# A graph network on one core: the node stages in parts of 16 down to 4 blocks, and the result stored by 112 and 15 partitions

## The chip, the cores and the metric

One Trainium2 chip, one of its cores. The metric is the time of one execution on the device, in microseconds (us); lower is better. The kernel before takes 9264.43 us (median of three runs, 9264.26 to 9265.6).

## What is computed

Four layers of a graph network over 12500 nodes with 64 features and 212500 edges that are sorted by their target node. Each adds its result to the node features and normalises them (`_layernorm` over 64 features).

```python
x = _layernorm(x + _L0_gnn_ref(x, src, dst))            # sum of neighbours, weighted by degrees
x = _layernorm(x + _L1_gnn_ref(x, edge_index, ...))     # attention, softmax per node; an inner layernorm
x = _layernorm(x + _L2_gnn_ref(x, edge_index, W, ...))  # sum of neighbours @ W + b, batch norm, relu
x = _layernorm(x + _L3_gnn_ref(x, node_vec1, ...))      # queries, keys, values, softmax per node, @ W_proj

# the batch norm of the third layer: its mean and variance run over all nodes
h = (x + agg) @ W + b
mu, var = jnp.mean(h, axis=0), jnp.var(h, axis=0)
h = jax.nn.relu(gamma * (h - mu) * jax.lax.rsqrt(var + BN_EPS) + beta)
```

The third layer's stage also computes the tables of the fourth (queries and two products of x with 64 x 64 matrices).

## The kernel before, in words

Each layer is an edge stage, a short carry stage and a node stage. An edge stage walks the sorted edges with the nodes' rows gathered by indirect DMAs of GpSimd, and leaves running sums in DRAM (`run_sum`, `run_softmax`). The node stages are what the change touches: `first_nodes_phase`, `attention_nodes_phase`, `batchnorm_phase` and `result_phase`, below stages one to four.

Nodes lie as 128 partitions by 98 blocks (`BLKS`): partition p holds nodes 98 p to 98 p + 97. Since 12500 is 127 x 98 + 54, the last partition has 54 real nodes (`REAL`). A block is thus one node per partition, 64 features each. The blocks are cut into seven parts of 14 (`PARTS`, `PBLK`), that is seven pairs (`PPAIR`).

What each node stage does:

- GpSimd gathers the finished sums, one indirect DMA per block, in the order of the blocks (`gather_nodes`, L876). A semaphore per part counts them.
- VectorE waits for a part's semaphore and works on the part. A small helper `step` makes it wait for each of its own results. `Norm` (L903 to L931) is the layernorm: in two halves of a part, mean, difference, then ScalarE's square, a reduction, ScalarE's root, a reciprocal and a product.
- `NodeProduct` (L945 to L980) multiplies a part by a weight matrix, two blocks at a time: TensorE transposes up to four pairs, ScalarE copies them to SBUF, TensorE multiplies into one of four PSUM banks, and VectorE evacuates pair by pair (`finish`). A fifth pair waits until a bank is free. VectorE takes the product of a part one round later: the round of part p does the first work on p, then evacuates p - 1.
- SyncE stores a part as soon as it is complete.

Stage one has one Norm and one product; behind its 98 gathers GpSimd's queue holds 98 scatters of a small table (`scatter_nodes`, L886), in the parts' order, each part after VectorE's word. Stage two has two Norms and no product. Stage three has two passes, since batch norm needs all nodes: the first takes the product and lets TensorE sum y and its square over the partitions (`total_of`, L1463, in runs of seven blocks at most), then come the statistics (L1517 to L1530), then the second pass: three passes over the part (L1535 to L1537), a Norm, the product with a 64 x 192 matrix (evacuated at L1449 and L1450), three more passes (L1544 to L1546), stores, and 98 scatters. Stage four prepares the softmax's quotient (L1917 to L1925), takes the product, adds (L1930), has a Norm, and stores the result: `out` has 12500 rows, so the first 127 partitions go in one DMA (L1892) and the last partition's rows in another (L1898). The next stage starts when all engines have come to a barrier behind the last store or scatter.

Of the kernel before, what the change touches and what calls it, by code (L numbers as in the profile page):

```python
# [13 lines left out]

# [10 lines left out]
ALU = mybir.AluOpType  # L25
# [12 lines left out]
PARTS = 7  # L38
PBLK = BLKS // PARTS
PPAIR = PBLK // 2  # L40
PAIRS = BLKS // 2
REAL = NODES - (P - 1) * BLKS
# [826 lines left out]
def blocks_of(part):  # L869
    return slice(part * PBLK, (part + 1) * PBLK)  # L870


def gather_nodes(pool, g, table, acc, sems):

    for b in range(BLKS):
        pool.indirect_dma_start(out=acc[:, b, :], out_offset=None, in_=table[:, :],  # L876
                                in_offset=bass.IndirectOffsetOnAxis(ap=g["lastrow"][:, b:b + 1], axis=0)
                                ).then_inc(sems[b // PBLK], 16)


def scatter_nodes(pool, g, table, rows, ready, sem):

    for b in range(BLKS):
# [6 lines left out]
def halves(part):  # L890

    return [slice(part * PBLK, part * PBLK + PPAIR), slice(part * PBLK + PPAIR, (part + 1) * PBLK)]


class Norm:
# [3 lines left out]
    def __init__(self, nc, m, g, name, x, sq, stat):  # L899
        self.nc, self.g, self.x, self.sq, self.stat = nc, g, x, sq, stat  # L900
        self.s_diff, self.s_sq, self.s_var, self.s_std = (m.sem(name + n) for n in ("diff", "sq", "var", "std"))

    def dve(self, dve, step, part, ready=None):  # L903

        v = self.nc.vector
        for bl in halves(part):
# [4 lines left out]
        for n, bl in enumerate(halves(part)):  # L911
            dve.wait_ge(self.s_sq, 2 * part + n + 1)
            v.reduce_sum(self.stat[:, 1, bl], self.sq[:, bl, 0:FEAT], axis=AX.X).then_inc(self.s_var, 1)  # L913
        for n, bl in enumerate(halves(part)):
# [9 lines left out]
    def act(self, act, part):  # L924
        for n, bl in enumerate(halves(part)):
            act.wait_ge(self.s_diff, 2 * part + n + 1)
            self.nc.scalar.activation(self.sq[:, bl, 0:FEAT], self.x[:, bl, :], ACT.Square).then_inc(self.s_sq, 1)  # L927
        for n, bl in enumerate(halves(part)):
# [5 lines left out]
class NodeProduct:  # L934
# [3 lines left out]
    def __init__(self, nc, m, g, name, x, w, width, finish, banks=None):  # L938
# [4 lines left out]
        self.groups = [(part * PPAIR + k, min(4, PPAIR - k)) for part in range(PARTS) for k in (0, 4)]  # L943
# [31 lines left out]
    def dve(self, dve, part):  # L975
        for pair in range(part * PPAIR, (part + 1) * PPAIR):
# [3 lines left out]
        dve.wait_ge(self.s_done, (part + 1) * PPAIR)  # L980
# [13 lines left out]
def first_nodes_phase(nc, io, g, dram):  # L994
    with ExitStack() as stack:
# [40 lines left out]
        def _(dve):  # L1036
# [7 lines left out]
            for part in range(PARTS + 1):  # L1044
                if part < PARTS:
                    bl = blocks_of(part)
                    xp, ap = x[:, bl, :], acc[:, bl, :]
                    dve.wait_ge(s_acc[part], 16 * PBLK)
# [996 lines left out]
```

## Time and profile before

| | us |
|---|---|
| median of three runs | 9264.43 |
| the profiled execution | 9267.57 |
| its span | 9265.8 |
| stage one, first gather to the next stage's first DMA | 2084.7 to 2345.1 |
| stage two | 4423.1 to 4586.0 |
| stage three, first pass | 6633.0 to 6784.0 |
| stage three, second pass | 6784.0 to 6946.6 |
| stage four | 9069.2 to 9265.8 |

Over the whole span GpSimd is busy 73%, VectorE 53%, TensorE 29%, ScalarE 10%. The rest of the time is the edge stages'.

Timeline rows give the start, the duration, the engine (DVE is VectorE, POOL GpSimd, PE TensorE, ACT ScalarE, SPq the queue of SyncE), the line, what is written from what, and in brackets the idle time before it with what ended it. A DMA_INDIRECT row of POOL is the time in which GpSimd prepares one; its data land later. Rows of a stretch give its bounds and length, then for PE, PEld, DVE, ACT and POOL the busy us with the count, then TensorE's granted clock as a share of 2.4 GHz, the mean busy share of the 16 DMA engines and GB/s. Rows of waits give who waited for what, us in total, times, and the longest.

### The profile page before, as it was taken

The numbers are of one execution on the slowest core, as the hardware profiler recorded it, in microseconds if no ns is written. First come the engines' busy times: TensorE is split into PE (matmuls) and PEld (weight loads), VectorE is DVE, ScalarE is ACT, GpSimd is POOL, SyncE is SP. The second block draws the span as 40 slices with busy tenths as digits, with TensorE's granted clock in tenths as the row PEclk, the third lists the DMA queues.
The fourth block names the chain that finished last, engine by engine and source line by source line (L and its number), as shares of the span: only waits on it lengthen the run. The fifth ranks groups of instructions, "written<-read, shape, count | busy, mean of one in ns | idle before, by whom it ended". The sixth has DMA issues, their size and how long they took to land. (4 is left out here: it accounts for less than half of the span.)

```text
span 9265.8 us, 124035 instructions
## 1 busy us (share of the span) xinstructions
PE 2695.0 (29%) x14951; PEld 1890.7 (20%) x14951; DVE 4906.0 (53%) x13853; ACT 937.6 (10%) x1712; POOL 6804.5 (73%) x7109
## 2 busy tenths in 40 slices
PE   5533221001000000000199400000135666666661
PEld 4422111001000000000033100000023444444441
DVE  9999664222233333333512222222258999899984
ACT  5300000000000000000277300000010000000000
POOL 7777777777777777776677777777757777777764
PEclk9999999996555555555599755555567777777775
DMA  1244333351232222222356422222234444434431
GB/s 47 68 137 135 111 111 111 118 176 59 50 80 71 71 68 71 68 70 60 110 209 228 145 64 55 64 55 55 59 92 151 142 142 140 136 130 138 134 111 55
DMA packets 406783, 948.87 MB, mean 102 GB/s; under 512 B 182998, under 2 KB 203671, under 8 KB 378676
## 3 DMA queue, kind: packets, MB, share of 16 engines
q0 software_dynamic: 227200, 240.97, 13.6%
q1 hardware_dynamic: 91160, 357.93, 10.3%
q10 hardware_dynamic: 87710, 343.96, 9.9%
q14 instruction: 692, 5.67, 0.2%
q8 instruction: 21, 0.34, 0.0%
HBM read 503.61 MB, written 438.68 MB: 102 GB/s over the span
## 5 line engine op out<-in xcount | busy, mean ns | idle before, releaser
L655 POOL DMA_INDIRECT edges_rows<-table,edges_idx x3250 | 3076.1, 946 | 994.8 <-issue 994.5
L298 POOL DMA_INDIRECT edges_rows<-x,edges_src x1623 | 1531.4, 944 | 521.8 <-issue 494.9
L298 POOL DMA_INDIRECT first_rows<-table,first_src x1309 | 1256.0, 959 | 400.9 <-issue 399.0
L311 DVE TENSOR_TENSOR_SCAN edges_rows<-edges_keep,edges_rows 128x64 f32<-128x64 f32 x1600 | 386.2, 329 | 1578.8 <-DMA edges_rows<-x,edges_src 1578.8
L742 DVE TENSOR_TENSOR_SCAN edges_at<-edges_factors,edges_at 128x64 f32<-128x64 f32 x3432 | 845.3, 332 | 0.0
L311 DVE TENSOR_TENSOR_SCAN first_rows<-first_flags,first_rows 128x64 f32<-128x64 f32 x1600 | 385.8, 327 | 594.0 <-issue 546.4
L1194 DVE TENSOR_TENSOR edges_delta<-edges_rows,edges_at 128x256 f32<-128x256 f32 x26 | 11.1, 427 | 1241.2 <-DMA edges_rows<-table,edges_idx 1241.2
L1255 PE MATMUL edges_score<-edges_w_edge,edges_attr 128*128 128x32 f32 x416 | 93.9, 402 | 1930.9 <-DMA edges_attr<-in_e 1930.9
L157 PE MATMUL first_count<-first_oh_lo,first_oh_hi 128*98 128x128 bf16 x3328 | 404.2, 315 | 809.9 <-DVE first_oh_lo L131 809.9
L857 PE MATMUL carry_ps<-g_ident,carry_both 128*68 128x128 f32 (+1 forms) x10 | 3.0, 421 | 2042.9 <-DVE carry_rpk L803 2042.9
L1844 PE MATMUL edges_turned<-g_ident,edges_rows 128*128 128x128 f32 x1664 | 483.9, 380 | 311.5 <-DMA edges_rows<-table,edges_idx 221.2
L1859 PE MATMUL edges_keys<-edges_w_kv,edges_weight 128*128 128x128 f32 x1664 | 405.3, 332 | 485.6 <-DVE edges_weight L1744 484.1
L157 PEld LDWEIGHTS first_count<-first_oh_lo,first_oh_hi 128*98 128x98 bf16 x3328 | 360.3, 202 | 853.8 <-DVE first_oh_lo L131 853.8
L1255 PEld LDWEIGHTS edges_score<-edges_w_edge,edges_attr 128*128 128x128 f32 x416 | 90.6, 330 | 1934.2 <-issue 1934.2
L742 DVE TENSOR_TENSOR_SCAN edges_run<-edges_falls,edges_run,edges_rows 128x64 f32 x1664 | 438.1, 336 | 32.7 <-issue 16.3
L1847 PE MATMUL edges_turned<-g_ident,edges_at 128*64 128x128 f32 x3328 | 441.0, 351 | 0.0
L742 DVE TENSOR_TENSOR_SCAN edges_run<-edges_factors,edges_run 128x64 f32<-128x64 f32 x1728 | 428.8, 330 | 0.0
L857 PEld LDWEIGHTS carry_ps<-g_ident,carry_both 128*68 128x68 f32 (+1 forms) x10 | 1.1, 152 | 2044.2 <-DVE carry_rpk L803 2044.1
L1859 PEld LDWEIGHTS edges_keys<-edges_w_kv,edges_weight 128*128 128x128 f32 x1664 | 308.2, 231 | 530.9 <-DVE edges_weight L1744 498.7
L1844 PEld LDWEIGHTS edges_turned<-g_ident,edges_rows 128*128 128x128 f32 x1664 | 310.0, 233 | 474.7 <-issue 392.4
L131 DVE TENSOR_TENSOR first_oh_lo<-first_iota,first_flags 128x1408 bf16<-128x1408 bf16 (+1 forms) x208 | 405.1, 1948 | 0.0
L298 POOL DMA_INDIRECT first_rows<-in_x,first_src x320 | 309.1, 966 | 100.9 <-issue 97.2
(299 smaller groups left out, 6051.9 us busy)
## 6 DMA issues: line engine op xcount, KB each, us to landing
run_softmax<-edges_run SPq DMA_DIRECT2D x52, 2304.0 KB
at_dst<-first_zeros ACTq DMA_DIRECT2D x26, 4224.0 KB
edges_at<-at_dst ACTq DMA_DIRECT2D x26, 4224.0 KB
edges_rows<-table SPq DMA_DIRECT2D x3328, 0.3 KB
edges_rows<-table ACTq DMA_DIRECT2D x3328, 0.3 KB
edges_attr<-in_e ACTq DMA_DIRECT2D x26, 2048.0 KB
weight<-edges_weight ACTq DMA_DIRECT2D x26, 2048.0 KB
edges_weight<-weight SPq DMA_DIRECT2D x26, 2048.0 KB
```

The costliest lines, as they stand in the source:

```text
L131: nc.vector.tensor_tensor(hist["oh_lo"][:, s, 0:own, :], hist["iota"][:, :].unsqueeze(1).to_broadcast([P, own, P]), bc(lo, P), ALU.is_equa ...
L157: last = nc.tensor.matmul(hist["count"][0:HI, c0:c0 + P], hist["oh_hi"][:, s, u, :], hist["oh_lo"][:, s, u, :], start=False, stop=False, s ...
L298: pool.indirect_dma_start(out=rows[:, k, u, :], out_offset=None, in_=table, in_offset=bass.IndirectOffsetOnAxis(ap=src[:, ch * STEP + u:ch ...
L311: last = nc.vector.tensor_tensor_scan(out=line, data0=keep, data1=line, initial=rows[:, (ch - 1) % ring, STEP - 1, f:f + 1] if ch else 0.0 ...
L655: pool.indirect_dma_start(out=rows[:, slot, u, 0:width], out_offset=None, in_=table, in_offset=bass.IndirectOffsetOnAxis(ap=idx[:, slot, u ...
L742: return nc.vector.tensor_tensor_scan(out=flat[:, ds(f + rw, STEP, rw)], data0=keep, data1=dflat[:, ds(df, STEP, dw)], initial=flat[:, ds( ...
L857: last = nc.tensor.transpose(ps[0:sums, n * P:(n + 1) * P], both[:, plane, :], g["ident"][:, :])
L1194: step(nc.vector.tensor_tensor(fall, rows[:, h, :, FEAT:FEAT + HEADS], at[:, h, 1:STEP + 1, :], ALU.add))
L1255: last = nc.tensor.matmul(score[:, h, k * 8 * HEADS:(k + 1) * 8 * HEADS], attr[:, h, k, :], w_edge[:, :], start=True, stop=True)
L1844: nc.tensor.matmul(out, rows[:, h, j:j + 2, :].rearrange("p a f -> p (a f)"), g["ident"][:, :], start=True, stop=False, skip_group_check=True)
L1847: last = nc.tensor.matmul(out[a * FEAT:(a + 1) * FEAT, :], at[:, h, 1 + j + a, FEAT:2 * FEAT], g["ident"][:, :], start=False, stop=a == 1, ...
L1859: last = nc.tensor.matmul(bank[:, i % 2, k * P:(k + 1) * P], weight[:, h, 4 * i + k, :], w_kv[:, part * P:(part + 1) * P], start=True, sto ...
```

## The change

The 98 blocks are cut into eight parts of 16, 16, 16, 16, 14, 10, 6 and 4 blocks (`SIZES`, in pairs), all even. Every loop over parts takes its slice from a list. `FALLING` is this order; `RISING` is the sizes reversed from block 0 on: 4, 6, 10, 14, 16, 16, 16, 16. `RISING` is used in the second pass of stage three (Norm, product, stores and scatters); everything else uses `FALLING`. A part's groups of pairs are two halves of at most four. The runs of the totals are now up to eight blocks, and the shift of the batch norm is the mean over the first eight blocks in place of seven. The result's DMA over 127 partitions becomes one over 112 and one over 15; the last partition's rows stay a DMA of their own.

```diff
-PARTS = 7
-PBLK = BLKS // PARTS
-PPAIR = PBLK // 2
 PAIRS = BLKS // 2
+SIZES = (8, 8, 8, 8, 7, 5, 3, 2)
+PARTS = len(SIZES)
+WIDE = 8
...
-def blocks_of(part):
-    return slice(part * PBLK, (part + 1) * PBLK)
+def layout(sizes):
+
+    return [slice(2 * (end - size), 2 * end) for size, end in zip(sizes, accumulate(sizes))]
+
+
+FALLING, RISING = layout(SIZES), layout(SIZES[::-1])
+
+
+def blocks_of(part, parts=FALLING):
+    return parts[part]
+
+
+def size_of(bl):
+    return bl.stop - bl.start
...
-def scatter_nodes(pool, g, table, rows, ready, sem):
-
-    for b in range(BLKS):
-        if b % PBLK == 0:
-            pool.wait_ge(ready, b // PBLK + 1)
-        pool.indirect_dma_start(out=table[:, :], out_offset=bass.IndirectOffsetOnAxis(ap=g["firstrow"][:, b:b + 1], axis=0),
-                                in_=rows[:, b, :], in_offset=None).then_inc(sem, 16)
...
+def scatter_nodes(pool, g, table, rows, ready, sem, parts=FALLING):
+
+    for part in range(PARTS):
+        pool.wait_ge(ready, part + 1)
+        for b in range(parts[part].start, parts[part].stop):
+            pool.indirect_dma_start(out=table[:, :], out_offset=bass.IndirectOffsetOnAxis(ap=g["firstrow"][:, b:b + 1], axis=0),
+                                    in_=rows[:, b, :], in_offset=None).then_inc(sem, 16)
+
+
+def halves(bl):
+
+    half = bl.start + size_of(bl) // 2
+    return [slice(bl.start, half), slice(half, bl.stop)]
...
-        self.groups = [(part * PPAIR + k, min(4, PPAIR - k)) for part in range(PARTS) for k in (0, 4)]
+        self.pairs = [range(bl.start // 2, bl.stop // 2) for bl in parts]
+        self.groups = [(pairs.start + k, count) for pairs in self.pairs
+                       for k, count in ((0, (len(pairs) + 1) // 2), ((len(pairs) + 1) // 2, len(pairs) // 2))]
...
-        norm = Norm(nc, m, g, "n", x, y, stat)
+        norm = Norm(nc, m, g, "n", x, y, stat, RISING)
...
-        starts = sorted(set(range(0, REAL, PPAIR)) | set(range(REAL, BLKS, PPAIR)) | {REAL})
+        prod3 = NodeProduct(nc, m, g, "q", x, w3, 3 * FEAT, finish, (prod.turned, prod.out, prod.xt), RISING)
+
+        starts = sorted({b for bl in FALLING for half in halves(bl) for b in (half.start, REAL)})
...
-            scatter_nodes(pool, g, dram["at_dst3"], tab[:, :, 0:QROW], s_tab, s_spread)
+            scatter_nodes(pool, g, dram["at_dst3"], tab[:, :, 0:QROW], s_tab, s_spread, RISING)
...
             whole = NODES // BLKS
+            even = whole // 16 * 16
             count = 0
             for part in range(PARTS):
                 bl = blocks_of(part)
 
                 sp.wait_ge(s_x, part + 1)
-                sp.dma_start(out[0:whole * BLKS, :].rearrange("(p b) f -> p b f", b=BLKS)[:, bl, :], x[0:whole, bl, :]
-                             ).then_inc(s_out, 16)
-                count += 1
+                for p0, p1 in ((0, even), (even, whole)):
+                    sp.dma_start(out[p0 * BLKS:p1 * BLKS, :].rearrange("(p b) f -> p b f", b=BLKS)[:, bl, :], x[p0:p1, bl, :]
+                                 ).then_inc(s_out, 16)
+                    count += 1
```

## Rows read from the trace of the kernel before

**Rows 1.** Stretches: stages two, three's second pass, four (columns: see the profile section)

```profile
4423.00:4586.00 163.00, 0.00 (x0) 0.00 (x0) 122.65 (x218) 25.14 (x57) 111.27 (x98) 0.50 0.28 84
6784.00:6947.00 163.00, 54.92 (x147) 31.06 (x147) 109.57 (x225) 19.03 (x42) 103.67 (x98) 0.64 0.51 121
9069.00:9265.80 196.80, 36.02 (x147) 31.55 (x147) 93.69 (x196) 19.44 (x43) 109.41 (x98) 0.53 0.20 52
```

**Rows 2.** Timeline, stage one: first scatter, last VectorE pass (start us, us, engine, line)

```profile
2217.86 0.98 POOL L886 DMA_INDIRECT at_dst<-nodes_at,g_firstrow  x1 [0.30 <-issue]
...
2233.34 0.19 DVE L1056 COPY nodes_at<-nodes_tab 128x56 f32<-128x56 f32 x1
```

**Rows 3.** Timeline, end of stage two

```profile
4547.15 0.20 DVE L1301 TENSOR_SCALAR nodes_inv<-nodes_acc 128x56 f32<-128x56 f32 x1 [3.14 <-DMA nodes_acc<-run_softmax,g_lastrow]
...
4562.95 0.94 POOL L876 DMA_INDIRECT nodes_acc<-run_softmax,g_lastrow  x1 [0.30 <-issue]
...
4565.43 0.19 DVE L1301 TENSOR_SCALAR nodes_inv<-nodes_acc 128x56 f32<-128x56 f32 x1 [0.67 <-DMA nodes_acc<-run_softmax,g_lastrow]
...
4566.44 1.09 DVE L1304 TENSOR_TENSOR nodes_y<-nodes_acc,nodes_inv 128x896 f32<-128x896 f32 x1
...
4581.97 0.63 DVE L918 TENSOR_TENSOR nodes_x<-nodes_x,nodes_stat 128x448 f32<-128x448 f32 x1
```

**Rows 4.** Timeline, stage three, end of the first pass

```profile
6759.70 0.94 POOL L876 DMA_INDIRECT nodes_acc<-run_sum,g_lastrow  x1 [0.30 <-issue]
...
6762.21 1.09 DVE L1500 TENSOR_TENSOR nodes_acc<-nodes_acc,g_has 128x896 f32<-128x896 f32 x1 [13.84 <-DMA nodes_acc<-run_sum,g_lastrow]
...
6766.19 3.19 PE L1463 MATMUL nodes_total<-nodes_y,nodes_real 128*128 128x448 f32 x4
...
6784.01 1.09 DVE L1535 TENSOR_TENSOR nodes_y<-nodes_y,nodes_std 128x896 f32<-128x896 f32 x1
```

**Rows 5.** Timeline, stage three, second pass

```profile
6810.63 1.08 DVE L1535 TENSOR_TENSOR nodes_y<-nodes_y,nodes_std 128x896 f32<-128x896 f32 x1
...
6810.99 1.58 POOL L886 DMA_INDIRECT at_dst<-nodes_tab,g_firstrow  x1 [50.35 <-DVE nodes_tab L1546]
...
6820.06 0.42 DVE L1449 TENSOR_TENSOR nodes_tab<-nodes_out,nodes_b 128x256 f32<-128x256 f32 x1
...
6825.04 0.42 DVE L1449 TENSOR_TENSOR nodes_tab<-nodes_out,nodes_b 128x256 f32<-128x256 f32 x1 [0.66 <-PE nodes_out L962]
...
6828.62 1.08 DVE L1535 TENSOR_TENSOR nodes_y<-nodes_y,nodes_std 128x896 f32<-128x896 f32 x1
...
6943.27 0.96 POOL L886 DMA_INDIRECT at_dst<-nodes_tab,g_firstrow  x1 [0.30 <-issue]
```

**Rows 6.** Timeline, end of stage four

```profile
9186.16 1.37 POOL L876 DMA_INDIRECT nodes_acc<-run_softmax,g_lastrow  x1 [0.30 <-issue]
...
9206.78 1.38 POOL L876 DMA_INDIRECT nodes_acc<-run_softmax,g_lastrow  x1 [0.30 <-issue]
...
9213.17 0.19 DVE L1917 TENSOR_SCALAR nodes_inv<-nodes_acc 128x56 f32<-128x56 f32 x1 [5.83 <-DMA nodes_acc<-run_softmax,g_lastrow]
...
9217.34 1.09 DVE L1925 TENSOR_TENSOR nodes_y<-nodes_y,nodes_tmp 128x896 f32<-128x896 f32 x1
...
9236.93 0.62 DVE L918 TENSOR_TENSOR nodes_x<-nodes_x,nodes_stat 128x448 f32<-128x448 f32 x1
```

**Rows 7.** SyncE: last store's issue (timeline); its waits (us, times, longest)

```profile
9237.58 0.23 SPq L1892 DMA_DIRECT2D out<-nodes_x  x1
...
SPq L1865 <- DMA out<-nodes_x: 27.0, 1, 27.0
...
SPq L1261 <- DMA x<-nodes_x: 2.1, 1, 2.1
```

**Rows 8.** Busy time by stretch: store of x2 alone, store of the result alone

```profile
4582.60:4586.00 3.40, 0.00 (x0) 0.00 (x0) 0.00 (x0) 0.00 (x0) 0.00 (x0) 0.50 0.33 135
9240.00:9264.00 24.00, 0.00 (x0) 0.00 (x0) 0.00 (x0) 0.00 (x0) 0.00 (x0) 0.50 0.06 26
```

More of the change, by code:

```diff
@@ L13 @@
 from contextlib import ExitStack
+from itertools import accumulate
 import numpy as np
@@ L890, in halves @@
-def halves(part):
-    return [slice(part * PBLK, part * PBLK + PPAIR), slice(part * PBLK + PPAIR, (part + 1) * PBLK)]
+def layout(sizes):
[5 more added lines that the diff above has]
+    return bl.stop - bl.start
+def gather_nodes(pool, g, table, acc, sems):
+    for part in range(PARTS):
+        for b in range(FALLING[part].start, FALLING[part].stop):
+            pool.indirect_dma_start(out=acc[:, b, :], out_offset=None, in_=table[:, :],
+                                    in_offset=bass.IndirectOffsetOnAxis(ap=g["lastrow"][:, b:b + 1], axis=0)
+                                    ).then_inc(sems[part], 16)
@@ new lines, in scatter_nodes @@
+def scatter_nodes(pool, g, table, rows, ready, sem, parts=FALLING):
+    for part in range(PARTS):
+        pool.wait_ge(ready, part + 1)
[5 more added lines that the diff above has]
+    return [slice(bl.start, half), slice(half, bl.stop)]
@@ L905, in dve @@
         v = self.nc.vector
-        for bl in halves(part):
+        for bl in halves(self.parts[part]):
             x, mean = self.x[:, bl, :], self.stat[:, 0, bl]
@@ L910, in dve @@
             v.tensor_tensor(x, x, bc(mean, FEAT), ALU.subtract).then_inc(self.s_diff, 1)
-        for n, bl in enumerate(halves(part)):
+        for n, bl in enumerate(halves(self.parts[part])):
             dve.wait_ge(self.s_sq, 2 * part + n + 1)
             v.reduce_sum(self.stat[:, 1, bl], self.sq[:, bl, 0:FEAT], axis=AX.X).then_inc(self.s_var, 1)
-        for n, bl in enumerate(halves(part)):
+        for n, bl in enumerate(halves(self.parts[part])):
             x, var = self.x[:, bl, :], self.stat[:, 1, bl]
@@ L924, in act @@
     def act(self, act, part):
-        for n, bl in enumerate(halves(part)):
+        for n, bl in enumerate(halves(self.parts[part])):
             act.wait_ge(self.s_diff, 2 * part + n + 1)
             self.nc.scalar.activation(self.sq[:, bl, 0:FEAT], self.x[:, bl, :], ACT.Square).then_inc(self.s_sq, 1)
-        for n, bl in enumerate(halves(part)):
+        for n, bl in enumerate(halves(self.parts[part])):
             act.wait_ge(self.s_var, 2 * part + n + 1)
@@ L934, with __init__ @@
 class NodeProduct:
-    def __init__(self, nc, m, g, name, x, w, width, finish, banks=None):
+    def __init__(self, nc, m, g, name, x, w, width, finish, banks=None, parts=FALLING):
         self.nc, self.g, self.x, self.w, self.width, self.finish = nc, g, x, w, width, finish
@@ L975, in dve @@
     def dve(self, dve, part):
-        for pair in range(part * PPAIR, (part + 1) * PPAIR):
+        for pair in self.pairs[part]:
             dve.wait_ge(self.s_mm, pair + 1)
@@ L979, in dve @@
                         ).then_inc(self.s_done, 1)
-        dve.wait_ge(self.s_done, (part + 1) * PPAIR)
+        dve.wait_ge(self.s_done, self.pairs[part].stop)
 def node_view(ap):
@@ L1461, in total_of @@
             for b0, b1 in runs:
-                if (b1 - 1) // PBLK == part:
+                if FALLING[part].start <= b0 < FALLING[part].stop:
                     last = nc.tensor.matmul(total[:, half, 0:(b1 - b0) * FEAT], g["ones"][:, :] if b0 < REAL else real[:, :],
@@ L1468, in by_feature @@
         def by_feature(half):
-            return total[:, half, 0:PPAIR * FEAT].rearrange("p (b f) -> p f b", f=FEAT)
+            return total[:, half, 0:WIDE * FEAT].rearrange("p (b f) -> p f b", f=FEAT)
         @block.sync
@@ L1476, in _ @@
             for part in range(PARTS):
-                bl = blocks_of(part)
+                bl = blocks_of(part, RISING)
                 sp.wait_ge(s_tab, part + 1)
@@ L1532, in _ @@
                 if part < PARTS:
[L1533 removed]
+                    bl = blocks_of(part, RISING)
                     xp, yp = x[:, bl, :], y[:, bl, :]
[L1535 to L1536 removed]
+                    step(nc.vector.tensor_tensor(yp, yp, over_blocks(std, size_of(bl)), ALU.mult))
+                    step(nc.vector.tensor_tensor(yp, yp, over_blocks(beta, size_of(bl)), ALU.add))
                     step(nc.vector.scalar_tensor_tensor(out=xp, in0=yp, scalar=0.0, in1=xp, op0=ALU.max, op1=ALU.add))
```

37 lines of the change are left out of this document (15 added, 22 removed).

## The prediction

> **What bounds the kernel now.** I read the busy time by stretch first, for the stages that the change touches: four node stages, each of which gathers 98 blocks (one indirect DMA of GpSimd per block), works on them part by part on VectorE, and stores or scatters [rows 1]. GpSimd's pace is near 1.4 us a block wherever VectorE runs beside it (111.27 us busy over 98 in stage two, plus 0.30 us between two of them) and 1.26 us where it runs alone (0.96 and 0.30, [rows 5]). Then I read the end of each stage in the timeline, since only what follows the last gather or scatter can be moved by other part sizes. The edge stages between them are not touched, so I take their time as it is.
>
> The reader is to see four different ends. Stage one: the first scatter follows the last gather by 0.30 us, and VectorE has finished all parts 15.5 us later, with 98 scatters of 1.26 us still to run [rows 2]: GpSimd is the bound from end to end. Stage two: the last block's gather starts at 4562.95, its data are there at 4565.43 (2.5 us), and VectorE then works 17.2 us on 14 blocks; its idle time before the last two parts was 3.14 and 0.67 us, so it is nearly full while the gather runs [rows 3]. Stage three, first pass: from the last landing (6762.21) to the second pass (6784.01) 21.8 us [rows 4]. Second pass: 26.7 us until the first scatter, then the scatter queue is never empty until 6944.2 [rows 5]. Stage four: landing 6.4 us after the last gather, 24.4 us of VectorE until 9237.55, and then 27.0 us in which SyncE waits for a store of the result alone [rows 6, 7]. In that wait the 16 DMA engines are 0.06 busy, which is one of 16, at 26 GB/s; the store of x2 over 128 partitions after stage two shows 0.33, 135 GB/s and a wait of 2.1 us [rows 7, 8].
>
> **The result's store.** A part's store is 127 x 14 x 256 bytes, 455 KB, at 26 GB/s 17.5 us on one engine. The last two stores are issued about 10 us apart, so the last one also waits for the one before: 27.0 us [rows 7]. The change makes it 112 partitions and 15, and the last part has 4 blocks (130 KB). If 112 goes over all engines like the 128 of x2, and 15 over whatever number, even over one (15 KB, 0.6 us), what is left is two issues of 0.23 us [rows 7], a landing of 2.1 us, and 1.0 us to the span's end, as now: 3.6 us in place of 28.2. **-24.6 us.** The row shows 0.06, one engine's share, for 127 partitions, and 0.33 for 128 [rows 8]. The Trainium skill (DMA: Bandwidth & Descriptors, Why a DMA increments its semaphore by 16 and not by 1) says why: a DMA from SyncE uses the largest number of engines up to 16 that divides the slowest dimension, 1 for 127; by it 112 gives 16 and 15 gives 15. The same engine also carries its share of each gather: that is how I read the landing of 6.4 us in stage four against 2.5 in stage two [rows 3, 6]. With spread stores I take 2.5 (bounds 2.5 and 4.5; a store in flight was still worth something in the middle of stage two).
>
> **VectorE's price of a part.** A pass over 896 elements takes 1.09 us, one over 448 0.62 [rows 3, 6]: 0.067 us a block of 64, and 0.155 fixed. Stage two makes 12 passes over a part's blocks (four over the whole part, four in each of two Norms, which go by halves), with its small ones 0.83 us a block; a part of 14 took 17.6 us beside the gather (4547.15 to 4564.8) and 17.2 alone, so it costs 6.0 + 0.83 n beside it, 5.6 + 0.83 n alone. For halves of two blocks I add 0.3, since ScalarE's answers are less covered.
>
> **Stage two, tail.** Gather pace 1.41 a block, last gather unmoved. The parts of 14, 10, 6 and 4 land 28, 14, 5.6 and 0 us before the last. The part of 14 is there at 4537.3 (2.5 behind its gather), when VectorE has just finished the last 16. From there it never idles: 17.6 + 14.3 + 10.9 + 9.2 = 52.0, end 4589.3 against 4582.6. The smaller last part saves nothing: four parts' fixed costs stand where the gather no longer gives slack. **+6.7 us** (bounds +5 and +10: landing at 4.5 instead of 2.5, against a little less fixed cost).
>
> **Stage one.** GpSimd bound before and after, the same 196 DMAs, one more wait. Cover of VectorE's work: the 98 scatters; if it were gone, 15 us. **0** (-1.5 to +1.5, by how VectorE's passes fall on GpSimd's).
>
> **Stage three, first pass.** After the last landing now: 2.2 us of passes, the product of the part before, 8 TensorE records of totals at 0.75 us each (448 columns at a granted clock of 0.5, four of them in 3.19, [rows 4]), then transposes, product, square and three runs of totals, and 2.9 us of statistics. With 6 and 4 blocks last, passes are 0.9 us, the totals of the 10-block part (8 records of 320 columns, some 4.3 us at 1.2 GHz) end 3.4 us after the landing, the last two pairs 2.3 us later, the totals of 6 and 4 blocks in 4.3 (192 and 128 columns): about 10 to where 18.9 stood, or 5.5 if TensorE is granted 2.4 GHz. I take 8 and 0.4 for wider reductions. **-10.5 us** (-8.5 to -13.5).
>
> **Stage three, second pass.** VectorE alternates a front F (three passes and a Norm) of part p with a back B (evacuation of pairs and three passes) of p-1. F: 9.4 for 14 blocks beside the scatter [rows 5], seven passes of 0.067, so 2.9 + 0.467 n. B: 8.6 for 14, where each pair beyond the fourth waits for TensorE (0.66 us idle on the row, 1.28 start to start), since there are four banks; the first four take 0.53 each, the rest 0.5 + 0.17 n. So B(4, 6, 10, 14, 16) = 2.3, 3.1, 5.2, 8.5, 10.0. From the start of the pass: the tables of 4, 6, 10, 14, 16 blocks are ready at 12.5, 23.2, 37.9, 56.7 and 77.1. GpSimd, at 1.43 a block beside VectorE, starts at 12.8 instead of 27 and runs dry at 18.5, 32.1, 52.4 and 76.9: idle 5.0 + 6.1 + 4.6 + 0.5 = 16.2. From then on it is the later one and never waits. Sum: 12.8 + 16.2 + 98 x 1.26 + 11 of slowing by VectorE (9.7 now) = 163.5 against 160.2. The 14 us gained at the start are given back in starvation. **+3.3 us** (-3 to +7: the four backs that starve it decide).
>
> **Stage four, tail.** Gather pace 1.47 (9186.16 to 9206.78 is 14 blocks). Front A: 5.3 for 14 (0.26 a block), back 9.6 each for the last two (24.4 less 5.3, halved), at 0.454 a block: A(14, 10, 6, 4) = 5.3, 4.2, 3.1, 2.6; back(16, 14, 10, 6, 4) = 10.5, 9.6, 7.7, 5.9, 5.0 [rows 6]. The part of 14 lands at 9206.8 - 29.5 + 2.5 = 9179.8, and from there VectorE is never idle: 5.3 + 10.5 + 4.2 + 9.6 + 3.1 + 7.7 + 2.6 + 5.9 + 5.0 = 53.9, end 9233.7 against 9237.55. **-3.9 us** (-1.5 to -7), all of it the faster landing.
>
> **Sum**: 0 + 6.7 - 10.5 + 3.3 - 24.6 - 3.9 = -29.0 us. The profiled execution took 9267.57 (span 9265.8), 3.1 above the median of 9264.43; I take the sum off both: 9238.6 for a profiled one, **9235 us** for the median.
>
> **Rivals.** (a) *The store stays as slow*: the split over partitions changes nothing of the rate of 26 GB/s. Then stores queue at 1.25 us a block: with landings at 6.4, VectorE ends near 9237.5; the part of 14 is stored by 9237, 10 by 9249, 6 by 9257, 4 by 9262, and stage four gains 3 in place of 28.5. Time 9261. Against it: 128 partitions already show 135 GB/s [rows 8]. The Trainium skill (DMA: Bandwidth & Descriptors, Rules for kernel authors) advises against two transfers to disjoint partition halves, which serialize, and would have it so. The trace speaks against applying it here, as 127 partitions do not go over all engines in the first place. 0.05.
> (b) *ScalarE's answers are exposed in the small halves*: every Norm of a small part waits for a square and a root. There are about 13 such Norms on the path (six in stage two, three in four, four in the second pass). At 0.6 us each 8 us: 9243 to 9249, 0.09. It ends slower than before from 2.3 us each on (30 / 13); square, root and their hops are some 1.3 us even with nothing beside them, so slower has 0.02.
> (c) *The small parts cost less than the fit*: second pass -3, stage two +4, first pass -13: 9224. 0.06.
> (d) *My forecast*, 9227 to 9243: 0.78.
>
> **Numbers.** A measurement of this kernel can tell about 0.2%, 18.5 us, from no change: the bound of "faster" is 9246. The stages' bounds add up to about 8 either way, and (b) and (c) widen that: 9223 to 9247. Faster: all of (d), (c) and half of (b), 0.90; same 0.08; slower 0.02.
>
> **What the profile will show.** Right: SyncE's last wait near 2 us; DMA share above 0.06 during stores; landing after stage four's last gather 2.5 to 4.5; VectorE in stage two working without a gap for some 52 us and ending near 4589; the second pass starting some 10 us earlier after the landing, with four idle gaps of GpSimd of 0.5 to 6 us. Wrong: a last wait of over 10 us (a); gaps in VectorE before the reduction and the reciprocal of small Norms over 0.5 us (b); no starvation of GpSimd in the second pass (c).

## The result, and the profile after

The changed kernel takes 9222.66 us (median of five runs, 9219.89 to 9225.96) beside 9264.43: a ratio of 0.9955, 95% interval 0.9944 to 0.9966, or 41.8 us less. The forecast was 9235, with a range from 9223 to 9247: the direction came out, the result lies 0.3 us under the range, and the gain was 12 us larger than forecast. Times are medians of undisturbed executions; one of the eight of run 6, at 11839.83 us, is left out. The profiled execution has a span of 9220.8 us beside 9265.8.

Busy time by stretch of the changed kernel, same stages and columns as [rows 1], and last the store of the final part alone. The row of stage two ends here with the next stage's first gather (4590.64), and that of [rows 1] with its first DMA (4586.0):

```profile
4417.00:4590.60 173.60, 0.00 (x0) 0.00 (x0) 124.83 (x250) 26.85 (x65) 112.24 (x98) 0.50 0.27 87
6773.60:6936.00 162.40, 56.60 (x147) 30.88 (x147) 111.67 (x244) 20.15 (x48) 101.91 (x99) 0.66 0.48 121
9057.00:9220.80 163.80, 36.50 (x147) 31.41 (x147) 95.94 (x217) 20.41 (x49) 107.00 (x98) 0.52 0.22 62
9218.00:9220.80 2.80, 0.00 (x0) 0.00 (x0) 0.00 (x0) 0.00 (x0) 0.00 (x0) 0.50 0.16 46
```

Stage four is 33 us shorter. Stage two is about 6 longer: from its first gather to the next stage's, as I count it from here on, 173.6 against 167.8 (4423.07 to 4590.89), and to the next stage's first DMA 168.4 against 162.9. GpSimd's busy time for the same 98 indirect DMAs moved too: 109.41 to 107.00 in stage four [rows 1]. Timeline of the changed kernel, the lines that answer to [rows 3] to [rows 6], in order of time (gathers are now L891, scatters L901):

```profile
4532.28 0.19 DVE L1319 TENSOR_SCALAR nodes_inv<-nodes_acc 128x56 f32<-128x56 f32 x1 [1.60 <-DMA nodes_acc<-run_softmax,g_lastrow]
...
4582.49 0.29 DVE L934 TENSOR_TENSOR nodes_x<-nodes_x,nodes_stat 128x128 f32<-128x128 f32 x1
...
6762.35 0.43 DVE L1518 TENSOR_TENSOR nodes_acc<-nodes_acc,g_has 128x256 f32<-128x256 f32 x1 [2.31 <-DMA nodes_acc<-run_sum,g_lastrow]
...
6773.65 0.43 DVE L1554 TENSOR_TENSOR nodes_y<-nodes_y,nodes_std 128x256 f32<-128x256 f32 x1
...
6786.10 1.31 POOL L901 DMA_INDIRECT at_dst<-nodes_tab,g_firstrow  x1 [25.12 <-DVE nodes_tab L1565]
...
6796.80 1.55 POOL L901 DMA_INDIRECT at_dst<-nodes_tab,g_firstrow  x1 [5.00 <-DVE nodes_tab L1565]
...
6811.30 1.69 POOL L901 DMA_INDIRECT at_dst<-nodes_tab,g_firstrow  x1 [6.24 <-DVE nodes_tab L1565]
...
6829.74 1.69 POOL L901 DMA_INDIRECT at_dst<-nodes_tab,g_firstrow  x1 [4.74 <-DVE nodes_tab L1565]
...
6849.25 1.69 POOL L901 DMA_INDIRECT at_dst<-nodes_tab,g_firstrow  x1 [0.70 <-DVE nodes_tab L1565]
...
9166.70 0.19 DVE L1938 TENSOR_SCALAR nodes_inv<-nodes_acc 128x56 f32<-128x56 f32 x1 [4.13 <-DMA nodes_acc<-run_softmax,g_lastrow]
...
9217.62 0.29 DVE L934 TENSOR_TENSOR nodes_x<-nodes_x,nodes_stat 128x128 f32<-128x128 f32 x1
```

In stage two VectorE is never idle for more than 0.2 us from 4532.28 (the part of 14) to 4582.78, 50.5 us. The second pass of stage three starts 11.3 us after the last landing (21.8 before, [rows 4]), its first scatter 12.45 us later (27.0 before, [rows 5]), and then GpSimd runs dry four times, 5.0, 6.2, 4.7 and 0.7 us. SyncE's wait for the last store, in its waits:

```profile
SPq L1884 <- DMA out<-nodes_x: 1.1, 1, 1.1
```

It was 27.0 [rows 7]. The last part's two stores end 2.9 us behind VectorE (9217.91 to 9220.8), with the DMA share at 0.16 instead of 0.06 [rows 8].

### The profile page after: what moved, and what is told of

It reads as the page before. It is cut to its first block and busy times, and to the rows that moved or that the text cites. A ratio compares the mean times of both kernels' runs of the same rounds, so it can differ in the third digit from the quotient of the medians.

```text
span 9220.8 us, 124208 instructions
## 1 busy us (share of the span) xinstructions
PE 2615.3 (28%) x14959; PEld 1849.3 (20%) x14959; DVE 4911.1 (53%) x13941; ACT 942.1 (10%) x1741; POOL 6796.1 (74%) x7109
## 3 DMA queue, kind: packets, MB, share of 16 engines
q1 hardware_dynamic: 92280, 357.93, 10.4%
## 5 line engine op out<-in xcount | busy, mean ns | idle before, releaser
L1863 PE MATMUL edges_turned<-g_ident,edges_rows 128*128 128x128 f32 x1664 | 443.6, 353 | 202.8 <-DMA edges_rows<-table,edges_idx 115.2
L1866 PE MATMUL edges_turned<-g_ident,edges_at 128*64 128x128 f32 x3328 | 408.2, 328 | 0.0
L1878 PE MATMUL edges_values<-edges_w_kv,edges_weight 128*128 128x128 f32 x1664 | 377.7, 315 | 0.0
```

The costliest lines, as they stand in the source:

```text
L1863: nc.tensor.matmul(out, rows[:, h, j:j + 2, :].rearrange("p a f -> p (a f)"), g["ident"][:, :], start=True, stop=False, skip_group_check=True)
L1866: last = nc.tensor.matmul(out[a * FEAT:(a + 1) * FEAT, :], at[:, h, 1 + j + a, FEAT:2 * FEAT], g["ident"][:, :], start=False, stop=a == 1, ...
L1878: last = nc.tensor.matmul(bank[:, i % 2, k * P:(k + 1) * P], weight[:, h, 4 * i + k, :], w_kv[:, part * P:(part + 1) * P], start=True, sto ...
```

## The experiments

The four kernels of the first group ran on one chip, on which the kernel before took 9277.7 us (median of 23 runs, 9263.8 to 9281.3; it was 9264.4 above and 9266 to 9267 on the chips of the other groups). There I read ratios, and the length of a stage within a trace, and not absolute times. The changed kernel was not run again beside them, so that where a run of the later groups is set against its 9222.7 us, some 3 us of the difference can be the chip's. In stage three's second pass "length" is from its first pass of VectorE to the end of the last scatter.

### 1. The store's split alone

Diff against the kernel before, and nothing else of the change:

```diff
-                sp.dma_start(out[0:whole * BLKS, :]...[:, bl, :], x[0:whole, bl, :]).then_inc(s_out, 16)
+                for p0, p1 in ((0, even), (even, whole)):
+                    sp.dma_start(out[p0 * BLKS:p1 * BLKS, :]...[:, bl, :], x[p0:p1, bl, :]).then_inc(s_out, 16)
```

> The kernel before (seven parts of 14 blocks), with one part of the change: each store of the result over 127 partitions becomes one over 112 and one over 15. My theory (a transfer from SyncE over 127 partitions goes over one engine of 16, and slows the landing of gathers that share that engine): the landing after stage four's last gather falls from 6.4 to 2.5 us, so VectorE ends near 9233.7 instead of 9237.55, SyncE's last wait from 27.0 to 2 to 3 us, the store tail from 28.2 to 4 to 5 us; in all -27.5, 9237 us. Rival (two transfers to disjoint partitions serialise, no gain): 9264, last wait 27. Rival (the landing has another cause): -24, 9240, with 6.4 still there.

Ratio 0.9972 (0.9962 to 0.9983), that is -26 us. Timeline and wait:

```profile
9218.98 0.94 POOL L876 DMA_INDIRECT nodes_acc<-run_softmax,g_lastrow  x1 [0.30 <-issue]
...
9245.27 0.63 DVE L918 TENSOR_TENSOR nodes_x<-nodes_x,nodes_stat 128x448 f32<-128x448 f32 x1
...
SPq L1865 <- DMA out<-nodes_x: 2.2, 1, 2.2
```

VectorE's first pass on the last part starts at 9221.51, 2.5 us behind the last gather (6.4 before), and it ends 24.4 us later, as before [rows 6]. From VectorE's end to the span's end it is 4.3 us instead of 28.2. Both rivals fall: the time fell by 26 us, and the landing with it. The Trainium skill (DMA: Bandwidth & Descriptors, Rules for kernel authors) advises against transfers to disjoint partition halves; here the one transfer of 127 used one engine (DMA share 0.06, [rows 8]), so that the rule did not apply.

### 2. The parts alone, with one store over 127 partitions

```diff
-                for p0, p1 in ((0, even), (even, whole)):
+                for p0, p1 in ((0, whole),):
```

> The changed kernel with its part sizes and orders, but the result's store over 127 partitions in one transfer as before. My theory: stages one to three as in the changed kernel (-12 us with the edges), and in stage four the stores queue on one engine at 1.25 us a block, so that the sum of 98 blocks, 122 us from the first part's store on, ends at about the same distance as before: landing again over 4 us, last wait over 8 us, 9246 to 9250 us. Rival (smaller last parts by themselves shorten the store's tail and the landing): last wait below 5, 9228 to 9235 us.

Ratio 0.9988 (0.9979 to 0.9998), -11 us where I had -14 to -18: stage four takes 197.9 us (196.6 before, 163.7 with the split), so all of the gain lies in the other stages. The wait is 12.4 us, but the wait no longer tells the whole: rows of SyncE's queue, a landing, and the stretch behind VectorE's end at 9227.50; last a row of the kernel before:

```profile
9192.30 14.27 SPq L1918 DMA_DIRECT2D out<-nodes_x  x1
9206.63 43.69 SPq L1912 DMA_DIRECT2D out<-nodes_x  x4
...
9152.45 0.94 POOL L891 DMA_INDIRECT nodes_acc<-run_softmax,g_lastrow  x1 [0.30 <-issue]
9159.42 0.24 DVE L1937 TENSOR_SCALAR nodes_inv<-nodes_acc 128x64 f32<-128x64 f32 x1 [7.41 <-DMA nodes_acc<-run_softmax,g_lastrow]
...
9228.00:9262.00 34.00, 0.00 (x0) 0.00 (x0) 0.00 (x0) 0.00 (x0) 0.00 (x0) 0.50 0.07 25
```
```profile
9187.01 8.13 SPq L1898 DMA_DIRECT2D out<-nodes_x  x1
```

The issue of the last partition's rows (L1918) takes 14.27 us right behind a store over 127 partitions: SyncE stands in its own issue. That was so in the kernel before already, where the same issue (L1898) took 7.7 to 8.1 us in three parts and 0.54 in one; in the changed kernel it takes 0.7 to 0.8. The last four issues end at 9250.32, 22.8 us behind VectorE, and then comes the wait. From VectorE's end to the span's end are 36.5 us. The landings stay slow: VectorE starts on a part 5.6, 7.0 (rows above) and 4.3 us behind its last gather, where it is 2.4 to 2.5 in the changed kernel. And yet VectorE ends 161.4 us after the stage's first gather, about as early as in the changed kernel (160.8; 168.4 before). The smaller parts by themselves do not shorten the store; my rival (a) of the prediction, which had given them 3 us, was even a little too kind.

### 3. Cut at 113 instead of 112

```diff
-            even = whole // 16 * 16
+            even = 113
```

> The changed kernel with the result's store cut at partition 113 instead of 112: two transfers as well, but 113 is a prime. My theory (what counts is that the number of partitions can be dealt out evenly over the engines): the 113 go over one engine at 26 GB/s as the 127 did; last wait over 8 us, DMA share 0.06 in it, as slow as with one transfer of 127: 9245 to 9250 us. Rival (what counts is that there are two transfers, or that the part is small): last wait 2 to 3, 9223 us.

Ratio 0.9979 (0.9969 to 0.9989), 19 us better than before and 22 worse than the change (0.9955). Stretch behind VectorE's end (9226.65):

```profile
9227.00:9254.00 27.00, 0.00 (x0) 0.00 (x0) 0.00 (x0) 0.00 (x0) 0.00 (x0) 0.50 0.07 27
```

27.9 us from VectorE's end to the span's end at 27 GB/s, where 112 and 15 left 2.9. The wait alone (5.4) missed my 8, since here too SyncE stands in its issues: the last one ends at 9248.15, 21.5 us behind VectorE. Landings are slow here too (5.5, 7.0 and 6.0 us), and VectorE ends 160.5 us after the first gather. One partition more, still two transfers: what decides is the count of partitions. Whether it must be a multiple of 16, or only have a large enough divisor, 112, 113 and 127 do not tell apart. The Trainium skill's rule on this (DMA: Bandwidth & Descriptors, Why a DMA increments its semaphore by 16 and not by 1) gives one engine for 113; the DMA share of 0.07, about one of sixteen, agrees.

### 4. The second pass in falling order

```diff
-FALLING, RISING = layout(SIZES), layout(SIZES[::-1])
+FALLING, RISING = layout(SIZES), layout(SIZES)
```

> The changed kernel with the second pass of stage three also in falling order, 16 blocks first. My theory (the earlier first scatter of the rising order is given back in starvation): the first scatter comes two fronts and a back of 16 blocks after the start, 10.4 + 10.4 + 10.0 = 30.8 us instead of 12.45, and GpSimd then never runs dry: 30.8 + 98 x 1.26 + 8 = 162.3 against 159.0, so +3.3 us: 9226. Rival (what the queue starts earlier is gained in full): +18.4, 9241 us.

Ratio 0.9956 (0.9940 to 0.9973), no different from the change. Timeline:

```profile
6778.14 1.23 DVE L1554 TENSOR_TENSOR nodes_y<-nodes_y,nodes_std 128x1024 f32<-128x1024 f32 x1
...
6808.39 1.72 POOL L901 DMA_INDIRECT at_dst<-nodes_tab,g_firstrow  x1 [43.06 <-DVE nodes_tab L1565]
```

First scatter 30.25 us behind the start (forecast 30.8), no gap after it, length 160.7; the rising order takes 158.8 and 159.6 in runs 2 and 3 on the same chip. So an earlier start by 18 us is worth 1 to 2 us (I had 3.3). The rest goes into starvation.

### What was still open, and a reading

The sum was 16 us short in the span (next section), and most of that lay in GpSimd's preparations (the busy time of an indirect DMA on GpSimd), which I had taken as unchanged. Alone one takes 0.94 us. I looked at what VectorE does when a longer one begins. Timeline of the kernel before, stage one, and the last two rows from stage two:

```profile
2103.49 0.94 POOL L876 DMA_INDIRECT nodes_acc<-run_sum,g_lastrow  x1 [0.30 <-issue]
2103.53 1.09 DVE L1049 TENSOR_TENSOR nodes_acc<-nodes_acc,g_root_in 128x896 f32<-128x896 f32 x1 [14.97 <-DMA nodes_acc<-run_sum,g_lastrow]
2104.65 1.09 DVE L1050 TENSOR_TENSOR nodes_x<-nodes_x,nodes_acc 128x896 f32<-128x896 f32 x1
2104.74 1.82 POOL L876 DMA_INDIRECT nodes_acc<-run_sum,g_lastrow  x1 [0.30 <-issue]
...
4462.92 0.62 DVE L908 TENSOR_REDUCE nodes_stat<-nodes_x 128x7 f32<-128x448 f32 x1
4463.00 0.94 POOL L876 DMA_INDIRECT nodes_acc<-run_softmax,g_lastrow  x1 [0.31 <-issue]
```

The preparation at 2103.49 began 0.04 us ahead of a pass and is not touched. That at 2104.74 began 0.09 us behind L1050's start, when 1.00 us of it was left, and took 0.88 us more. A reduction (one input) of which 0.54 us is left at 4463.00 costs nothing. The changed kernel, where a pass over 16 blocks is as long as the pace of the preparations (1.25 us):

```profile
2105.55 1.28 DVE L1067 TENSOR_TENSOR nodes_acc<-nodes_acc,g_root_in 128x1024 f32<-128x1024 f32 x1 [17.57 <-DMA nodes_acc<-run_sum,g_lastrow]
2105.57 0.95 POOL L891 DMA_INDIRECT nodes_acc<-run_sum,g_lastrow  x1 [0.30 <-issue]
2106.82 0.94 POOL L891 DMA_INDIRECT nodes_acc<-run_sum,g_lastrow  x1 [0.30 <-issue]
2106.86 1.22 DVE L1068 TENSOR_TENSOR nodes_x<-nodes_x,nodes_acc 128x1024 f32<-128x1024 f32 x1
...
2126.03 1.23 DVE L1067 TENSOR_TENSOR nodes_acc<-nodes_acc,g_root_in 128x1024 f32<-128x1024 f32 x1 [11.58 <-DMA nodes_acc<-run_sum,g_lastrow]
2126.13 1.94 POOL L891 DMA_INDIRECT nodes_acc<-run_sum,g_lastrow  x1 [0.31 <-issue]
...
4437.64 6.69 DVE L1314 TENSOR_TENSOR nodes_x<-nodes_x,nodes_beta 128x6272 f32<-128x6272 f32 x1 [24.63 <-DMA nodes_beta<-in_ln_beta]
4438.25 6.89 POOL L891 DMA_INDIRECT nodes_acc<-run_softmax,g_lastrow  x1 [0.30 <-issue]
```

So the theory: a preparation that begins inside a pass with two operands in SBUF waits for what is left of it, less 0.12 us (1.13 left, 1.00 more; 6.08 left, 5.95 more). The pass must have begun at least 0.05 us ahead: the one at 2105.55, 0.02 us ahead of a preparation, holds nothing and is itself longer by 0.06. A pass starts when a part lands, about two preparations behind the last one of its part, so whether it comes just before or just after a preparation is decided by some 0.1 us. The Trainium skill (SBUF — State Buffer, Who interferes with whom) says that a VectorE instruction with two SBUF inputs contends with a GpSimd instruction that reads SBUF, and that the port pair they share is "an exclusive lock". The rows agree for a preparation that begins inside a pass; a pass that begins inside a preparation is not held (1.22 us at 2106.86). That a preparation reads SBUF is my inference. The same section reports a probe in which tensor_tensor did not stall a DMA: here it does, and these rows decide.

### 5. The changed kernel with a delay of 0.1 us in stage one

```diff
                     dve.wait_ge(s_acc[part], 16 * size_of(bl))
+                    step(nc.vector.memset(nap[:, :], 0.0))
```

> The changed kernel with a one-element write of VectorE ahead of the first pass of each part in stage one; nothing else. My theory (a preparation of GpSimd that begins while VectorE is inside a pass with two operands in SBUF waits until that pass ends, and one that begins before the pass is not touched): the first pass (L1067 in the changed kernel) began 0.10 us before a preparation in 4 of 8 parts, each of which cost 0.95 us, 3.8 of the 7.2 us of slowing. Begun some 0.1 us later it starts behind the preparation: no such preparation, slowing in stage one's gather 3 to 5 us instead of 7.2, gather 125 to 127.5 us instead of 129.45. Rival (the slowing goes by how much work VectorE does, not by its place): 7.2 as before or a little more.

### 6. The kernel before with a delay of 0.3 us in stage one

```diff
                     dve.wait_ge(s_acc[part], 16 * PBLK)
+                    for _ in range(3):
+                        step(nc.vector.memset(nap[:, :], 0.0))
```

> The kernel before (seven parts of 14), with three one-element writes of VectorE ahead of the first pass of each part in stage one, some 0.27 us; nothing else. My theory (what stage one gained from parts of 16 is the place of two passes against GpSimd's preparations): with 14 blocks two passes of 1.09 us begun together with a preparation bring the second (L1050) 0.09 us ahead of the next one, 1.25 us later, and each such preparation waits 0.87 us; begun 0.27 us later both start behind their preparations. Six or seven such waits go: slowing in stage one's gather 4.5 to 6.5 us instead of 10.55, gather 126.5 to 129 us instead of 132.8, the gain of the parts of 16 and more, without them. Rival (larger parts slow less because there are fewer passes): 10 to 11 us, 132.5 to 133.5.

Busy time over stage one's gather, in this order: before, changed, changed with the delay, before with the delay:

```profile
2084.70:2217.60 132.90, 29.77 (x122) 25.90 (x122) 56.84 (x126) 16.76 (x36) 103.25 (x98) 0.75 0.29 86
```
```profile
2084.30:2213.80 129.50, 29.35 (x124) 26.65 (x124) 59.47 (x131) 16.37 (x35) 99.90 (x98) 0.77 0.26 85
```
```profile
2084.30:2210.90 126.60, 29.04 (x124) 26.45 (x124) 59.62 (x138) 16.39 (x35) 96.97 (x98) 0.78 0.29 87
```
```profile
2084.30:2212.10 127.80, 30.32 (x122) 26.31 (x122) 58.15 (x144) 16.79 (x36) 98.14 (x98) 0.75 0.29 89
```

The 98 preparations of each gather, added up from their timeline rows, less 98 x 0.944 are the slowing: 10.6, 7.2, 4.3 and 5.5 us (the busy times above are unrounded and give 0.1 to 0.2 more), where the delayed ones were expected at 3 to 5 and 4.5 to 6.5. VectorE has the same work or a little more in the delayed ones, so the rival (slowing by the amount of work) falls. The same place in the kernel before, without and with the delay:

```profile
2123.92 1.09 DVE L1050 TENSOR_TENSOR nodes_x<-nodes_x,nodes_acc 128x896 f32<-128x896 f32 x1
2124.01 1.81 POOL L876 DMA_INDIRECT nodes_acc<-run_sum,g_lastrow  x1 [0.30 <-issue]
```
```profile
2122.81 0.94 POOL L876 DMA_INDIRECT nodes_acc<-run_sum,g_lastrow  x1 [0.30 <-issue]
2122.97 1.09 DVE L1053 TENSOR_TENSOR nodes_x<-nodes_x,nodes_acc 128x896 f32<-128x896 f32 x1
2124.06 0.95 POOL L876 DMA_INDIRECT nodes_acc<-run_sum,g_lastrow  x1 [0.30 <-issue]
```

Until the next stage's first gather the kernel before gains 6.4 us by the delay (2345.76 to 2339.33), more than the parts of 16 gave it (2340.33). The whole time: 9221.9 us (three runs) for the changed kernel with it, against 9222.7, and 9259.2 for the kernel before with it (9266.1 without, on the same chip), ratio 0.9993 (0.9982 to 1.0004). So the gain of a stage is shown in the trace; in the whole time it is too small to be told apart, and in the first case it had been lost again by stage four (9056.3 against 9057.2 at its first gather), in an edge stage that nothing touched.

### 7. The small operands in PSUM

Of the changed kernel, here the Norm; likewise root_in in stage one, the inverse sums in stages two and four, gamma and beta in stage two, scale and shift in the second pass:

```diff
-            x, mean = self.x[:, bl, :], self.stat[:, 0, bl]
+            x, mean = self.x[:, bl, :], self.psum[:, 0, bl]
...
-            step(v.reciprocal(var, var))
-            last = v.tensor_tensor(x, x, bc(var, FEAT), ALU.mult)
+            inverse = self.psum[:, 1, bl]
+            step(v.reciprocal(inverse, var))
+            last = v.tensor_tensor(x, x, bc(inverse, FEAT), ALU.mult)
```

> The changed kernel with the small second operands of VectorE's passes in PSUM instead of SBUF: the means and the inverse deviations of every Norm (all stages), root_in in stage one, the softmax's inverse sums in stages two and four, gamma and beta in stage two, scale and shift of the batch norm in the second pass. Same passes, same order; one to two tiny copies more in stages one and two. My theory (only a pass with two operands in SBUF holds off a preparation): slowing in the gathers of stages one, two and four falls from 7.2, 19.6, 14.3 us to 0.5 to 4, 3, 4 (what is left are the sums of two large SBUF arrays), in the second pass from 7.75 to 1.5. Stage two is then VectorE's: first landing at 22.5, then 8 x 6.0 + 98 x 0.83 = 129 us, and 3.4: 155 to 159 instead of 169. In all -4 - 10 - 10 - 3 = -27: 9196 us (9188 to 9206). Rival (any pass beside a preparation slows it; an operand in PSUM only adds to VectorE's passes): +0 to +5 us, 9223 to 9228.

9197.8 us (four runs, 9193.4 to 9199.3), ratio to before 0.9923 (0.9907 to 0.9940): 24.9 us less than the changed kernel, where I had 27. Busy time over the gathers of stages one and two, then the pass over all of x, now with beta in PSUM:

```profile
2084.40:2208.30 123.90, 28.50 (x125) 25.59 (x126) 60.38 (x133) 16.95 (x36) 94.27 (x98) 0.80 0.29 89
4412.20:4537.00 124.80, 0.00 (x0) 0.00 (x0) 98.31 (x167) 19.27 (x41) 95.21 (x98) 0.50 0.34 105
...
4433.13 6.69 DVE L1320 TENSOR_TENSOR nodes_x<-nodes_x,nodes_par 128x6272 f32<-128x6272 f32 x1
4433.46 0.94 POOL L891 DMA_INDIRECT nodes_acc<-run_softmax,g_lastrow  x1 [0.30 <-issue]
4434.71 0.94 POOL L891 DMA_INDIRECT nodes_acc<-run_softmax,g_lastrow  x1 [0.30 <-issue]
```

The same pass of 6.69 us beside which a preparation took 6.89 now holds nobody off. The slowing in the gathers of stages one, two and four is 1.5, 2.5 and 4.8 us (7.2, 19.6 and 14.3 in the changed kernel), and 2.8 in the second pass (7.75, expected 1.5). Stage two's gather is 17 us shorter (141.8 to 124.75), the stage 11.9 (173.6 to 161.8; to the next stage's first DMA, which my 155 to 159 counted, it is 156.8): VectorE is now its bound and waits for no landing. Stage four is 5.5 us shorter where I had 10, and stage three 6.2; the edge stages, which the edit does not touch, took 5.9 longer in this execution.

### 8. Stage two in seven parts, and a version that beats both

```diff
+SEVEN = layout((7,) * 7)
...
-            for part in range(PARTS):
-                bl = blocks_of(part)
+            for part in range(len(SEVEN)):
+                bl = blocks_of(part, SEVEN)
```

> The changed kernel with stage two in seven parts of 14 blocks again (its gather, two Norms and stores), all else as changed. My theory (the fixed cost of four small parts stands where the gather gives no slack): stage two from its first gather to the next stage's 167.8 instead of 173.6, so -5.8 us: 9217. Rival (the last part's lateness matters more): slower than the changed kernel by up to 3 us.

9218.3 us (four runs, 9217.3 to 9220.0), 4.4 below the changed kernel (about 7 by the ratios to the kernel before, 0.9947 and 0.9955); stage two 168.45 us against 173.6, -5.2 where -5.8 was expected. On top of run 7:

> The kernel of the run before, and stage two in seven parts of 14. My theory: stage two is now VectorE's from its first landing on, 7 x 6.0 instead of 8 x 6.0 and a first part that lands 2.5 us earlier: -6 to -8 us against the run before, 9189 us. Rival (the gather is still what ends last in stage two): -3 to 0.

9193.2 us (four runs, 9188.8 to 9196.9), 4.6 below run 7; stage two 157.3, -4.5: less than the 6 to 8 that I expected. Last, loads and sizes of stage four:

```diff
-            dve.wait_ge(s_in, 64)
+            dve.wait_ge(s_in, 48)
...
+                if part == 0:
+                    dve.wait_ge(s_h, 16)
...
+LAST = layout((8, 8, 8, 7, 7, 6, 5))
```

> The kernel with operands in PSUM and stage two in seven parts, and two things more: in stage two x, gamma and beta are loaded ahead of h and the addition of beta waits for them alone; stage four in parts of 16, 16, 16, 14, 14, 12 and 10 blocks. My theory: VectorE is the bound in stage two from the end of its loads on, so the addition of 6.7 us goes into the load of h: -6.7; in stage four the last four parts (14, 10, 6, 4) had 27 us of VectorE behind the last landing, the new sizes one fixed cost of 4.8 us less: -4 to -6. In all -11 to -13 against 9193: 9181 us. Rival (the load of h is what both wait for, and the larger last part costs in stage four what the count gives): 0 to -3.

9182.4 us (four runs, 9181.3 to 9185.6), ratio to before 0.9908 (0.9891 to 0.9924): 84 us below the kernel before on the same chip (9266.1), and 40 below the changed one. Against the version before it (9193.2, another chip) it is 10.8 us less, but the traces show only half of that: 3.0 in stage four (155.5 to 152.5, expected 4 to 6), and of the expected 6.7 in stage two only 2.1 (157.3 to 155.2). The intervals of the two ratios overlap (0.9905 to 0.9938 for the earlier version), so the size of this last step stays open. Its VectorE in stage two now waits for landings again:

```profile
DVE nodes_par L1321 <- DMA nodes_x<-x: 14.9, 1, 14.9
DVE nodes_inv L1328 <- DMA nodes_acc<-run_softmax,g_lastrow: 7.1, 4, 3.9
```

The addition did move ahead (VectorE waits 14.9 us for the loads instead of 24.4), and the gather took over as the bound, a third case between my theory and its rival.

## Why the prediction came out as it did, step by step

| step | forecast | measured | from |
|---|---|---|---|
| stage one | 0 | -5.0 | gather 132.81 to 129.45, scatters 125.15 to 123.51 |
| stage two | +6.7 | +5.8 | 167.8 to 173.6 |
| stage three, tail of the first pass | -10.5 | -10.4 | 21.8 to 11.3 us behind the last landing |
| stage three, second pass | +3.3 | -1.2 | 160.2 to 159.0 |
| stage four, VectorE's end | -3.9 | -7.6 | 168.4 to 160.8 behind the first gather |
| store's tail | -24.6 | -25.4 | 28.2 to 2.9 |
| edge stages and the rest | 0 | -1.2 | what is left |
| span | -29.0 | -45.0 | 9265.8 to 9220.8 |

The profiled execution of the kernel before was 3.1 us above its median, and that of the changed kernel at its median, so that by the medians the change gave 41.8 where the sum had 29.0.

**The store** was right. Runs 1 to 3 show it: -24 us for the tail by the split alone (28.2 to 4.3), while 27.9 and 36.5 us stay with 113 partitions and with one transfer.

**The landing** was right as a mechanism (6.4 to 2.5 us by the split alone, 4.3 to 7.0 without it), and wrong as what stage four gains: "**-3.9 us** (-1.5 to -7), all of it the faster landing". With seven parts the faster landing is worth 2.6 us (run 1: VectorE ends 165.8 us after the first gather, 168.4 before). But runs 2 and 3 have the new parts and slow landings, and end at 161.4 and 160.5, beside 160.8 in the changed kernel. So the smaller parts gave the 7 us without it: in run 2 the gather takes 134.3 us instead of 139.0, since the preparations are slowed less (12.2 us against 16.8), and VectorE ends 28.6 us behind the start of the last gather instead of 30.8. Beside run 2 the split moves VectorE's end by only 0.6, since with it the gather is slowed 2.2 us more (14.3 against 12.2).

**Stage two** was right in mechanism and nearly in size: 50.5 us of VectorE without a gap, where the fit gave 52.0. The first kernel of run 8 takes 5.2 of it back by undoing that part alone. **The tail of the first pass** came within 0.1 by luck: I had taken 8 us between 10 with TensorE at 1.2 GHz and 5.5 at 2.4 GHz. It had 2.4 GHz (granted clock 1.00 from 6762.4 to 6770.5), and took 8.3 (6762.35 to 6770.69), 2.8 more than my term for that clock.

**The second pass**: the first scatter at 12.45 (forecast 12.8), the starvation 15.5 us net of the usual 0.3 (forecast 16.2): "The 14 us gained at the start are given back in starvation", and run 4 shows it from the other side. The term that was mis-sized is "11 of slowing by VectorE (9.7 now)": it measured 7.75.

**The steps that failed** are two: what the faster landing gains in stage four (above), and, the larger, stage one, "0 (-1.5 to +1.5, by how VectorE's passes fall on GpSimd's)". It named the right thing and gave it a bound without pricing it. A preparation that meets a pass over a whole part waits up to 1.0 us, and in stage one of the kernel before five gathers and one scatter met L1050 and one gather met L1049; in the changed kernel four gathers did, which makes 2.4 of the 5.0 us. Most of the rest is L918, the last pass of a Norm's half: seven waits of 0.43 us became one. The same term is in "Gather pace 1.47" of stage four: the gather took 136.57 us for 138.98, 2.4 us less. Slowing of GpSimd by VectorE summed to 8.3 us less over the four stages (-5.0, +0.9, +0.4, -2.2, -2.5 for stage one, two, first pass, second pass, stage four), where I had +1.3. That is 9.6 of the 16 us missed in the span. Runs 5 and 6 show its cause in stage one by moving the passes alone, run 7 in stages one, two, four and the second pass by taking the second SBUF operand of most passes away. That in the second pass and stage four the place of the passes, and not their number, made the 2.2 and 2.5 us was not run by itself.

**The range** missed by 0.3 us: "The stages' bounds add up to about 8 either way", but added plainly they give 15.6 below and 12.9 above. About 8 comes out only if the stages miss independently of each other; the misses of stage one, the second pass and stage four went one way, and in large part by one cause, the slowing.

The rest: small parts cost less than the fit (51.2 us without a gap in stage four from 9166.70, forecast 53.9), 0.8 in the store, and 1.2 outside the stages, which moves by that much between executions anyway. **The rivals**: the store that stays slow fell by run 1. Exposed answers of ScalarE in small Norms (b) are absent; VectorE's waits for ScalarE in the last 54 us of stage two of the changed kernel:

```profile
DVE nodes_stat L929 <- ACT nodes_acc L943: 0.7, 4, 0.2
```

That is 0.7 us in four waits, where the price was 0.6 for each of 13 Norms. Cheaper small parts (c), at 0.06, gave nearly the right time (9224), but mostly for another reason: of its own terms stage two gave 0.9 of its 2.7 us, the first pass nothing of its 2.5, and the second pass 4.5 of its 6.3, 3.3 of it by less slowing.

## What to carry to other kernels

Look at the partition count of every store: 127 or 113 partitions went over one DMA engine at 26 GB/s, 112 and 15 together left 2.9 us of tail (what 15 alone uses no run shows), and the slow one also delayed gathers that had nothing to do with it. Where GpSimd's indirect DMAs are the bound, look in the timeline at what VectorE was doing when each long preparation began, and take the small second operand of those passes from PSUM: that was worth 25 us here, more than all part sizes together (41.8 less the 26 of the split alone). Smaller parts first or last move waiting from one end of a stage to the other; add up fixed costs and starvation before counting the head start.

## What the runs showed of the hardware that I had not expected

- A preparation of an indirect DMA that begins inside a two-operand pass of VectorE waits for the rest of that pass less 0.12 us (0.88, 1.00 and 5.95 us more); with one of the operands in PSUM it took 0.94 us beside the same pass. In stage two this is 19.6 us of slowing against 2.5.
- The reverse is small: a pass that begins 0.01 to 0.04 us ahead of a preparation is longer by 0.04 to 0.08 us (1.28 against 1.22 at 2105.55) and does not hold it off; one that begins 0.02 us or more behind its start is not touched (1.22 at 2106.86).
- An operand in PSUM did not make these passes longer: 6.69 us for 6272 elements in both.
- SyncE's issue of the last partition's rows took 14.27 us (run 2) and 7.7 to 8.1 (kernel before) behind a store over 127 partitions, and 0.7 to 0.8 behind the split one. SyncE's wait then shows only a part of the store's cost (12.4 of 36.5 us), and the stretch without any busy engine shows all.
